# A graph network kernel: the radial network of its last layer moved from three rounds into the setup and the round ends

## The diff under test

The embedding of all edges is computed once, in the setup, in one tile `emb` of 80x2500: ten blocks of 2500 edges, eight bases each, on 80 partitions. Ten transfers bring the lengths (each copied to eight partitions), DVE clamps, ACT does Square and Exp over the whole tile, DVE multiplies by the cut-off. It stays in the core's memory; `radial` and `hidden` in DRAM are gone. To make room, `mask` goes from BF16 to unsigned bytes.

The layers take two groups at a time, one on each half of the 128 partitions: `mw0` and `mw1` become block-diagonal (five blocks 80x128, and 128x128), `mw2` is there twice, and its bias goes through a third `b_wide`. This makes 25 items, one for two groups. An item is one matmul by `mw0` (L850 of the new file), one by `mw1` (L861), and two `by_rows` with bias (L639, L642); ACT does Silu, Silu and two Copy; SP stores two groups of `edge_w`.

The items run in a new function `radial(r)` of PE and of ACT at the end of rounds 0 to 6: four at each of the ends of rounds 0 to 3, three at each of rounds 4 to 6 (`AFTER`). On PE the first matmul of item i, the last ones of item i-2 and the second one of item i-1 follow each other. If the next round runs beside the node chain, PE waits ahead of `gcn3(A)` for ACT to be done with the chunk (`part.starts`). SP issues the chunk's stores (`weight_stores`) behind the next round's first loads. Everything radial in the bodies of rounds 3, 6 and 7 is gone, and so are the loads and stores there.

```diff
-        mask = sb("mask", [128, E], BF16)
+        mask = sb("mask", [128, E], U8)
...
+        AFTER = {**{r: range(4 * r, 4 * r + 4) for r in range(4)},
+                 **{r: range(3 * r + 4, 3 * r + 7) for r in range(4, 7)}}
+        assert AFTER[6].stop == PAIRS
+        SPAN = WIDE // C
+        weight_bank = ("h3", "x2T")
+
+        def double(i):
+
+            q, lo = divmod(i, SPAN)
+            return q, lo, (2 * q * SPAN + lo, (2 * q + 1) * SPAN + lo)
 
...
+            for q in range(BLOCKS):
+                setup(length[q * NB:(q + 1) * NB, :],
+                      a["edge_weight"][q * WIDE:(q + 1) * WIDE].unsqueeze(0).to_broadcast([NB, WIDE]))
+            for h in range(2):
+                setup(mw2[h * HID:(h + 1) * HID, :], a["mlp_w2"])
+                for i in range(2):
+                    setup(mb[h * HID:(h + 1) * HID, i:i + 1], a[f"mlp_b{i}"].rearrange("(p o) -> p o", o=1))
+
+
+            sp.wait_ge(s["setup_dve"], 4)
...
+            for q in range(BLOCKS):
+                sp.dma_start(mw0[q * NB:(q + 1) * NB, q // 2, q % 2 * HID:(q % 2 + 1) * HID], a["mlp_w0"]
+                             ).then_inc(s["setup_out"], 16)
+            for h in range(2):
+                sp.dma_start(mw1[h * HID:(h + 1) * HID, h * HID:(h + 1) * HID], a["mlp_w1"]
+                             ).then_inc(s["setup_out"], 16)
...
+            def weight_stores(r):
+                for i in AFTER.get(r, ()):
+                    for h, g in enumerate(double(i)[2]):
+                        wait(sp, "m3_sb", 2 * i + h)
+                        transfer(sp, edge_rows(edge_w, g), w_rows[i % 2][h], put_w[i % 2][h])
```

PE's part and the wait at the head of a round; ACT's part has the same loop, with Silu, Copy, Silu:

```diff
+                if part.starts:
+                    stop = AFTER[r - 1].stop
+                    for i, value in ((1, stop), (2, stop), (3, 2 * stop)):
+                        wait(pe, f"m{i}_sb", value - 1)
...
+
+            def radial(r):
+
+                if r not in AFTER:
+                    return
+                K = CHAIN_AT[r]
+                m, t = (2 * min(K - i, PAIRS + NODE_PAIRS - 1) + 1 for i in (1, 2))
+                wait(pe, "h1_sb", m)
+                wait(pe, "h2_sb", m)
+                wait(pe, "h3_sb", t)
+                wait(pe, "x2_T_sb", m)
+                if r < 2:
+                    wait(pe, "loc1_sb", min(m, 2 * PAIRS - 1))
+                    wait(pe, "loc2_sb", min(m, 2 * PAIRS - 1))
+                pe.wait_ge(s["emb_rdy"], 1)
+                n, stop = AFTER[r].start, AFTER[r].stop
+                for i in range(n, stop + 2):
+                    if i < stop:
+                        q, lo, _ = double(i)
+                        wait(pe, "m1_sb", i - 1)
+                        mm(ps["h1"][:, 0:C], mw0[:, q, :], emb[:, lo * C:(lo + 1) * C], start=True, stop=True
+                           ).then_inc(s["m1_ps"], 1)
+                    if i - 2 >= n:
+                        wait(pe, "m3_sb", 2 * (i - 3) + 1)
+                        wait(pe, "m2_sb", i - 2)
+                        for h, bank in enumerate(weight_bank):
+                            half = slice(h * HID, (h + 1) * HID)
+                            by_rows(bank, hid2[i % 2][half], mw2[half, :], bias=2).then_inc(s["m3_ps"], 1)
+                    if n <= i - 1 < stop:
+                        wait(pe, "m2_sb", i - 2)
+                        wait(pe, "m1_sb", i - 1)
+                        mm(ps["h2"][:, 0:C], mw1[:, :], hid1[(i - 1) % 2], start=True, stop=True
+                           ).then_inc(s["m2_ps"], 1)
+
+            rounds(pe, body, radial)
```

More of the change, by code:

```diff
@@ L41 @@
 HID = 64
+BLOCKS = 10
+WIDE = E // BLOCKS
 SLOPE = 0.01
@@ L190, in gnn_kernel @@
         found = sb("found", [P, J, P])
[L191 to L199, removed]
+        hid1 = [work[b][:, 1, 0:C] for b in range(2)]
+        hid2 = [work[b][:, 2, 0:C] for b in range(2)]
+        w_rows = [[work[b][0:P, 3 + h, :].rearrange("p (j d) -> p j d", j=J) for h in range(2)] for b in range(2)]
         mid = [work[b][0:P, 0:2, :].rearrange("p q (j d) -> p (q j) d", j=J // 2) for b in range(2)]
@@ L311, in __init__ @@
                 self.beside = r not in ALONE and not (r == 6 and not self.third)
+                self.starts = r > 0 and r not in ALONE and isinstance(k, int) and k == 0
             def before(self):
@@ L788, in gcn3 @@
                     wait(pe, "h3_sb", t - 1)
-                    if r == 6 and k == 1:
-                        wait(pe, "m2_sb", 1)
                     wait(pe, "h2_sb", t)
@@ L933, in body8 @@
                     mids(1)
+            for i, value in ((1, PAIRS), (2, PAIRS), (3, 2 * PAIRS)):
+                wait(pe, f"m{i}_sb", value - 1)
             body8(0, True, False)
@@ L944, in f @@
                 return nc.scalar.activation(out_, in_, func, bias=bias, scale=scale)
+            act.wait_ge(s["emb_lo"], 2)
+            f(emb[:, :], emb[:, :], ACT.Square, bias=centre[0:BLOCKS * NB, 0:1], scale=float(NB - 1)
+              ).then_inc(s["emb_sq"], 1)
+            act.wait_ge(s["emb_sq"], 1)
+            f(emb[:, :], emb[:, :], ACT.Exp, scale=-0.5).then_inc(s["emb_exp"], 1)
             act.wait_ge(s["cols"], 2)
@@ L1177, in body, with radial @@
                 local(B, 2)
-                for i in (1, 2):
-                    radial_mlp(A, i)
-                    radial_mlp(B, i)
+            def radial(r):
+                if r not in AFTER:
+                    return
+                n, stop = AFTER[r].start, AFTER[r].stop
+                for i in range(n, stop + 2):
+                    if i < stop:
+                        wait(act, "m2_ps", i - 2)
+                        wait(act, "m1_ps", i)
+                        f(hid1[i % 2], ps["h1"][:, 0:C], ACT.Silu, bias=mb[:, 0:1]).then_inc(s["m1_sb"], 1)
+                    if i - 2 >= n:
+                        for h, bank in enumerate(weight_bank):
+                            wait_dma(act, put_w[i % 2][h], (i - 2) // 2, LOAD)
+                            wait(act, "m3_ps", 2 * (i - 2) + h)
+                            f(w_rows[i % 2][h], rows(bank), ACT.Copy).then_inc(s["m3_sb"], 1)
+                    if n <= i - 1 < stop:
+                        wait(act, "m3_ps", 2 * (i - 3) + 1)
+                        wait(act, "m2_ps", i - 1)
+                        f(hid2[(i - 1) % 2], ps["h2"][:, 0:C], ACT.Silu, bias=mb[:, 1:2]
+                          ).then_inc(s["m2_sb"], 1)
             def finish(r):
```

198 lines of the change are left out of this document (37 added, 161 removed).

## The program it belongs to

```python
def _radial_embedding(r):
    x = jnp.clip(r / R_MAX, 0.0, 1.0)
    centers = jnp.arange(NB, dtype=jnp.float32) / (NB - 1)
    sigma = 1.0 / (NB - 1)
    emb = jnp.exp(-0.5 * ((x[:, None] - centers[None, :]) / sigma) ** 2)
    emb = emb * NB ** 0.5 * (r <= R_MAX).astype(jnp.float32)[:, None]
    return emb
...
emb = _radial_embedding(edge_length)
h = jax.nn.silu(emb @ mlp_w0 + mlp_b0)
h = jax.nn.silu(h @ mlp_w1 + mlp_b1)
w = (h @ mlp_w2 + mlp_b2).reshape(-1, 4, MUL)
```

## Baseline

| | |
|---|---|
| median of 3 runs | 4120.7 us (4118.86 to 4121.67) |
| profiled execution, its own time | 4119.41 us |
| its span | 4117.6 us |
| busy: PE, DVE, ACT, POOL | 2988.7, 3178.9, 2326.6, 2203.9 us |
| TensorE clock granted, mean | 0.792 of full speed |

### One profiled run, no edit

The page is one execution under the profiler, slowest core; times in us unless marked ns, Lnnn a source line. Parts: engine busy times, 40 slices in busy tenths (PEclk is TensorE's granted clock), DMA queues, the critical chain, the costliest instruction groups (busy, mean ns, idle before and its releaser), DMA issues.

```text
span 4117.6 us, 80158 instructions
## 1 busy us (share of the span) xinstructions
PE 2988.7 (73%) x16150; PEld 2262.4 (55%) x16150; DVE 3178.9 (77%) x10386; ACT 2326.6 (57%) x5908; POOL 2203.9 (54%) x2216
## 2 busy tenths in 40 slices
PE   5988878878878883222588878887999655466665
PEld 5986666656656662221466656664455455455443
DVE  7888888879989996877788878886333488776666
ACT  0007777767767774444689979887444466521111
POOL 1007777745545554555345445553444455477776
PEclk8559999999999995555799999998555555587776
DMA  3326676686666677888555645554444588733332
GB/s 94 93 67 164 188 193 189 191 163 149 147 126 152 147 149 134 162 161 157 137 154 158 164 133 163 159 153 123 128 119 119 143 211 212 182 105 98 98 98 78
DMA packets 793885, 592.85 MB, mean 144 GB/s; under 512 B 87884, under 2 KB 708509, under 8 KB 793804
## 3 DMA queue, kind: packets, MB, share of 16 engines
q1 hardware_dynamic: 723404, 449.52, 39.5%
q0 software_dynamic: 70400, 142.50, 19.0%
HBM read 342.79 MB, written 250.71 MB: 144 GB/s over the span
## 4 chain that ended last, share of the span: by engine, by line
DVE 28%; issue 17%; PE 17%; POOL 15%; ACT 13%; DMA 5%; SPq 2%; DVEq 1%; ACTq 1%; POOLq 0%
POOL g_src L561 8%; POOL g_dst L561 4%; DVE run L1457 4%; ACT x_out L944 3%; ACT e_out L944 3%; DVE z_st L1406 3%; POOL out_dram L615 3%; DMA work<-in_edge_weight_dram 3%; PE ps_e L648 3%; PE ps_h L822 2%; SPq L286 2%; DVE u_st L1406 2%; DVE v_sb L1501 2%; DVE v_sb L1498 2%; PE ps_h L671 2%
## 5 line engine op out<-in xcount | busy, mean ns | idle before, releaser
L561 POOL DMA_INDIRECT g_src<-table,index_slot_or_local x1000 | 978.2, 978 | 907.3 <-PE ps_e L637 499.9
L561 POOL DMA_INDIRECT g_src<-table,index_slot_or_zero x600 | 607.3, 1012 | 535.8 <-PE ps_e L637 313.2
L642 PE MATMUL ps_r<-ident,run 128*125 128x128 f32 x600 | 127.2, 345 | 451.5 <-DVE run L1457 449.0
L1457 DVE TENSOR_TENSOR_SCAN run<-mask,run,ps_e 128x500 f32<-128x500 f32 (+1 forms) x275 | 344.0, 1251 | 139.8 <-PE ps_e L637 114.3
L944 ACT ACTIVATE x_out<-v_sb,u_nb,u_rs 125x128 f32<-125x128 f32 x1000 | 411.5, 494 | 0.0
L561 POOL DMA_INDIRECT g_src<-in_x_dram,index_src x200 | 211.3, 1056 | 334.9 <-PE ps_xT L637 257.2
L642 PEld LDWEIGHTS ps_r<-ident,run 128*125 128x125 f32 x600 | 97.4, 231 | 514.6 <-DVE run L1457 403.7
L637 PE MATMUL ps_e<-ident,g_src 125*128 125x125 f32 x1300 | 237.2, 314 | 138.3 <-DMA g_src<-table,index_slot_or_local 109.4
L637 PEld LDWEIGHTS ps_e<-ident,g_src 125*128 125x128 f32 x1300 | 178.9, 164 | 251.6 <-issue 189.3
L770 PE MATMUL ps_h<-x2T,w_gcn 128*128 128x500 f32 x500 | 263.7, 610 | 51.9 <-ACT x2T L944 37.5
L648 PEld LDWEIGHTS ps_h<-w_gcn,h2T 128*125 128x125 f32 x2000 | 255.0, 192 | 65.8 <-issue 62.8
(11 more groups left out here) (251 smaller groups left out, 8051.1 us busy)
## 6 DMA issues: line engine op xcount, KB each, us to landing
table<-e_out SPq DMA_DIRECT2D x400, 224.0 KB
g_dst<-table SPq DMA_DIRECT2D x300, 224.0 KB
x_in<-in_x_dram SPq DMA_DIRECT2D x200, 224.0 KB
out_dram<-x_out SPq DMA_DIRECT2D x200, 224.0 KB
table<-loc SPq DMA_DIRECT2D x150, 224.0 KB
loc<-table SPq DMA_DIRECT2D x150, 224.0 KB
g_src<-table,index_slot_or_local POOLq DMA_INDIRECT x1000
work<-in_dst_ext_dram SPq DMA_DIRECT2D x50, 250.5 KB
```

The lines of the kernel that those rows point to most:

```text
L561: pool.indirect_dma_start(out=dst[:, j, :], out_offset=None, in_=src, in_offset=bass.IndirectOffsetOnAxis(ap=index[:, j:j + 1], axis=0)).t ...
L642: i = nc.tensor.transpose(rows(bank)[:, j, :], src[:, j * P:(j + 1) * P], ident[:, :])
L1457: v.tensor_tensor_scan(run[b][:, :], mask[:, bass.ds(g * C, C)], xT[b][:, :] if r == 0 else ps[e_bank(r, b)][:, 0:C], run[1 - b][:, C - 1: ...
```

## Measured

Run time went down by 1.6%.

The changed kernel takes 4053.3 us (median of 4 runs, 4042.24 to 4058.28) against 4119.78 before: the ratio is 0.9835, with a 95% interval of 0.9814 to 0.9856. The forecast was 3985, its range 3920 to 4080. The direction held and the time lies in the range, but the gain is 66 us where 135 were forecast.

What follows compares the result with a forecast made beforehand. Radial work was taken to limit three stretches: PE in round 6, no full engine in round 3, DVE mattering in round 7. 4119.4 - 128 - 56 - 7 + 44 + 12 = 3984, with 1.3 more 3985; range 3920 to 4080.

Steps and rivals of the forecast that it cites:

- Round 6: Edge-only round bound by PE: without radial matmuls a pair falls from 15.1 to 10.2 us, POOL's gathers next; gain 113.
- Round 3: Edge-only round: a pair falls from 16.25 to 14.0 us, between DVE's end and the DMA engines' 13.7 to 15.5; gain 56.
- The 12.5 for DVE alone: Round 3: with 4.0 us a pair removed on DVE, DVE alone would allow 12.3 to 12.5 us a pair.
- Round 7: DVE loses its 6.4 us wait for ACT's loc at L1561, behind ACT's two copies; gain 7 (0 to 15).
- The chunks: Radial items at the ends of rounds 0 to 6, partly covered by the gaps there: 44 us added (0 to 131).
- it comes out of the chunk warm: PE's first work of a new round, behind a chunk, no longer restarts at the low clock level: -2.5 us.
- The 2.4 for the cold start: PE restarts from idle at a chunk's head: 2.4 us added, about half the first item's loss at the low level.
- the deadline: End of round 2: chunk done at 1583.9, against the second group's transposes at 1583.16; 2 us counted.
- The low clock (4076): Rival 1: chunks run at the low clock level throughout, 91 us more, none hidden: 4076; chance 0.16.
- The slow byte scan: Rival 5: DVE's scans read the byte mask more slowly than BF16; at half as slow again 4205; chance 0.06.
- Setup: Eleven more loads 6.1, third bias set 3.1, clamp and last product 2.1 + 3.3; taken as 12 us added (6 to 15).
- The rule on table loads: ACT at chunk starts: a table load counted as 1.28 us; the skill's drain of about 1.38 would add 10 us in all.

Runs made afterwards that it cites:

- without chunks: The changed kernel with all 25 radial items left out of the round ends, round 8 reading another table in place of edge_w: 3958.1 us, 0.9609 of before.
- many-zero-rows run: The changed kernel with 125 zero rows in place of one in tables 0 to 2, gathers of rounds 1 to 3 spread over them: 4013.4 us, 0.9749.
- full-rows run: The changed kernel with the last layer's products on all 128 rows, against mw2 padded with zeros for the other group's half: 4022.5 us, 0.9769.
- warm start: The changed kernel with four unread matmuls behind the first matmul of each chunk, where PE stood still ahead of the first Silu: 4034.1 us, 0.981.
- beside the full rows: The changed kernel with full-row products, spread zero rows and the four unread matmuls at each chunk's head together: 3962.1 us, 0.9626.
- its own run: The kernel before with the mask in unsigned bytes in place of BF16 and nothing else changed: 4118.3 us, ratio 0.9994.

## Afterwards

### Why the prediction was right or wrong

The time lies in the range. Of the steps, those of rounds 6 and 3 held; those of round 7 and of the chunks failed, and the setup's was low.

**Round 6: right.** 10.2 a pair were forecast and 10.1 measured, with POOL's gathers as the bound; 128 us of gain were forecast, 123.5 measured without chunks.

**Round 3: right in mechanism, and in size partly by luck.** 56 forecast, 51.5 measured without chunks. The transfers took over, as the step had it, and the many-zero-rows run shows which: the gathers. But the 14.0 was the middle between two bounds, and both ends of the step were read low: from scan to scan a pair took 16.65 before, not 16.25, and takes 14.6 without chunks (15.0 beside them), so the difference came out nearly right. The 12.5 for DVE alone was 0.5 low.

**Round 7: a step that failed.** The 6.4 us of waiting for loc were put down to ACT's two copies in front of it. The copies are gone and the wait is still 6.4; a pair takes 13.4 as before, and the round gained 2.2, not 7.

**The chunks: the step that failed in size.** 44 forecast, 92 measured, 48 of the 68 us missed. Its parts, at the end of round 1: the chunk starts as forecast (first Silu 3.4 us ahead of the first gather) and takes 23.3 instead of 20.5; the head of the new round then takes 4.1 instead of 2.0. Two prices were wrong. By_rows was read from a row with 128-row operands and used for 64-row ones. And "it comes out of the chunk warm" is wrong: the clock is low behind the chunk, and by the end of round 4 already within it; the full-rows run, in which alone this was changed, brings back both (by_rows at 0.88, the head at 2.2) and 22 us in rounds 1, 2, 4 and 5. The 2.4 for the cold start was of the right order: the warm start makes the chunks at the ends of rounds 0 and 1 shorter by 1.7 and 2.1, but that at the end of round 2 longer by 1.0, and beside the full rows it takes 1.3 off a chunk in the mean. At the end of round 2 the deadline was wrong too: the second group's transposes at 1583.16 were taken, but the first group's began at 1576.83, and they are 19.3 us behind the first gather now instead of 10.0. Round 3's first scan is 8.5 us later against the mark than in the run without chunks, which is half of the 18 us that round 3 lost to its chunk; the other 9 lie in its 24 following pairs (15.0 against 14.6) and are not settled, as these pairs vary from run to run while one zero row is shared (14.5 in the full-rows run).

**Rivals.** The low clock (4076) was half of it: head and, at the end of round 4, tail of the chunks, never the whole. Against it the prediction said that three full-array steps of four stand back to back; of an item's four products only the one by mw1 uses all 128 rows, that by mw0 has 80 and the two by_rows 64. The slow byte scan is excluded by its own run.

**Setup.** 12 forecast, 18.4 measured by the first scan (15.6 by POOL's mark, which the product comes too late for), outside the term's range of 6 to 15. The term that was low is the loads (10.8 against 6.1), and not for the price of issuing them: SP's last of these loads is issued 4.5 us later than before (24.24 against 19.71), and DVE then starts 8.0 us behind it instead of 1.7. The third bias set took 3.2 as forecast, the clamp and the product less (1.4 and 2.7 against 2.1 and 3.3); together 18.1, so next to nothing of it lay in waits, for which the forecast had taken off 2.6. Round 8 is 3.3 us longer without any chunk, and the cause is open. Round 0 took 536 and 546 us in two runs with the same setup and the same code there, so the 0.6 and 1.2 in its row say nothing.

**The rule on table loads.** In ACT's timeline of the changed kernel:

```profile
848.76 1.28 ACT L929 ACT_TABLE_LOAD   x1
850.06 0.68 ACT L929 ACTIVATE work<-ps_h,mb 128x500 f32<-128x500 f32 x1
```

The Silu follows 0.02 us behind the load, so the sum went rightly by the row. The Trainium skill ("ScalarE: Activation LUTs", section "What ACT_TABLE_LOAD costs") adds a drain of about 1.38 us to a switch; nothing of it is seen on this path.

### What to carry to other kernels

Work that is put into a gap is priced by rows of its own shape: the height of the operands counts as well as the columns, and the clock has to be asked for at the work's head, at its end and behind it. When idle time is to be filled, look for an engine that idles all through a stage (PE in round 3) rather than for the gaps between stages, and mind the engine's order: an item that waits must not stand ahead of what others wait for. A stage bound by transfers may be bound by a single row that all of them read.

### What the runs showed of the hardware

Gathers of which many hit one row of DRAM took 431 ns a packet against 137 when those reads were spread over 125 rows, with the same bytes. They held the 16 DMA engines for 46.6% of the time, beside 48.8% of the plain transfers, and DVE waited for its rows; the plain transfers' own packets were not slower (28 ns against 31, by the same sum on the q1 lines). Products on 64 rows of the array took 1.06 us for by_rows against 0.88 on 128, and the bias behind them 0.36 against 0.22, with as many columns and at the same granted 1.00. PE busy without a break doesn't by itself have the full clock: it was granted 0.50 for 330 us in the earlier trace rows. Behind a chunk of half-height products it was granted 0.50 to 0.60, behind the same chunk at full height 1.00.
